# Picking the places of eight tiles at once in the ranking stage of a graph network kernel

## What was changed

The counts of all eight tiles of a group go into one PSUM bank, one bank for each of the two groups of a turn. When the next group begins, after its first window, VectorE makes one product of the eight rows with the eight one-hots and one sum, whose output is the integer places. TensorE signals its count rows once for each group, and waits once for each group for its bank. The masks for the next group no longer stand behind picks.

```diff
-        picked = s.sb("picked", [EP, 2, RG, HI], BF16)
-        place = s.sb("place", [EP, 2, RG], F32)
+        picked = s.sb("picked", [EP, RG, HI], F32)
...
-        count_rows = [s.ps(f"count_rows{b}", [EP, 2, HI]) for b in range(2)]
+        count_rows = [s.ps(f"count_rows{b}", [EP, RG, HI]) for b in range(2)]
...
-                    pool.wait_ge(places_ready, 2 * i + h + 1)
+                    pool.wait_ge(places_ready, 2 * i + h + 3)
...
-            def pick(n, h, u):
-                if u % 2 == 0:
-                    dve.wait_ge(count_rows_ready, n * RG + u + 3)
-                nc.vector.tensor_tensor_reduce(out=picked[:, h, u, :], in0=count_rows[u // 2 % 2][:, u % 2, :],
-                                               in1=oh_hi[:, h, :, u], scale=1.0, scalar=0.0, op0=ALU.mult,
-                                               op1=ALU.add, accum_out=place[:, h, u:u + 1]).then_inc(placed, 1)
+            def pick(n, h, before):
+                dve.wait_ge(count_rows_ready, n + 2)
+                nc.vector.tensor_tensor(picked[:, :, :], count_rows[h][:, :, :],
+                                        oh_hi[:, h].rearrange("p a u -> p u a"), ALU.mult).then_inc(product_ready, 1)
+                dve.wait_ge(product_ready, n + 1)
+                if before is not None:
+                    dve.wait_ge(scattered[h], ALL * before)
+                with nc.allow_low_precision(reason="the sum is taken in float32 and is a whole number under 2 ** 24"):
+                    nc.vector.tensor_reduce(place_i[:, h, :], picked[:, :, :], AX_X, ALU.add
+                                            ).then_inc(places_ready, 1)
...
                         if u == 0:
-
-                            dve.wait_ge(count_rows_ready, n * RG + 1)
-                            dve.wait_ge(placed, n * RG + 4)
+                            if h:
+                                pick(n - 1, 0, i if since >= 1 else None)
+                            elif since >= 1:
+                                pick(n - 1, 1, i - 1 if since >= 2 else None)
+                            dve.wait_ge(count_rows_ready, n + 1)
                             lo_hi(n + 1, 1 - h)
-                        pick(n, h, u)
                         if u == 7:
                             mask(n + 1, 1 - h)
-                    dve.wait_ge(placed, n * RG + RG + 4)
-                    if not first:
-                        dve.wait_ge(scattered[h], ALL * i)
-                    nc.vector.tensor_copy(place_i[:, h, :], place[:, h, :]).then_inc(places_ready, 1)
...
+            pick(NG - 1, 1, NG // 2 - 1)
...
-                if u % 2 == 0:
-                    pe.wait_ge(placed, n * RG + u + 2)
-                out = count_rows[u // 2 % 2][:, u % 2, :]
+                if u == 0:
+                    pe.wait_ge(places_ready, n + 1)
+                out = count_rows[h][:, u, :]
                 nc.tensor.matmul(out, lo_rows_f[:, h, q, v, :], counts[:, u % 2, :], start=True, stop=False)
-                nc.tensor.matmul(out, earlier[:, h, q, v, :], oh_hi[:, h, :, u], start=False,
-                                 stop=True).then_inc(count_rows_ready, 1)
+                last = nc.tensor.matmul(out, earlier[:, h, q, v, :], oh_hi[:, h, :, u], start=False,
+                                        stop=True)
+                if u == RG - 1:
+                    last.then_inc(count_rows_ready, 1)
```

More of the change, by code:

```diff
@@ L323, in rank_and_build @@
         updated = s.sem("updated")
-        placed = s.sem("placed")
+        product_ready = s.sem("product_ready")
         places_ready = s.sem("places_ready")
@@ L421, in _, with turn @@
             dve.wait_ge(iota_ready, 1)
-            dve.sem_inc(placed, 4)
+            dve.sem_inc(places_ready, 2)
             lo_hi(0, 0)
             mask(0, 0)
-            def turn(i, first):
+            def turn(i, since):
                 before, offset = load_ranges(nc, g["win_table"], DVE, i * WT, WT, MOST)
@@ L432, in turn @@
                         if u == 0:
-                            dve.wait_ge(count_rows_ready, n * RG + 1)
-                            dve.wait_ge(placed, n * RG + 4)
+                            if h:
[3 more added lines that the diff above has]
+                            dve.wait_ge(count_rows_ready, n + 1)
                             lo_hi(n + 1, 1 - h)
-                        pick(n, h, u)
                         if u == 7:
                             mask(n + 1, 1 - h)
-                    dve.wait_ge(placed, n * RG + RG + 4)
-                    if not first:
-                        dve.wait_ge(scattered[h], ALL * i)
-                    nc.vector.tensor_copy(place_i[:, h, :], place[:, h, :]).then_inc(places_ready, 1)
-            turn(0, True)
-            with dve.Fori(1, NG // 2) as i:
-                turn(i, False)
+            turn(0, 0)
+            turn(1, 1)
+            with dve.Fori(2, NG // 2) as i:
+                turn(i, 2)
+            pick(NG - 1, 1, NG // 2 - 1)
         @block.scalar
```

## The program it belongs to

```python
def reference(x, src, dst, edge_attr_32, edge_attr_64, edge_weight, ...):
    edge_index = jnp.stack([src, dst])
    h = jnp.maximum(_layernorm(x, axis=-1), 0.0)
    x = x + _L0_gnn_ref(h, edge_index, edge_attr_32, ...)   # segment sum, max, mean over src
    h = jnp.maximum(_layernorm(x, axis=-1), 0.0)
    x = x + _L1_gnn_ref(h, src, dst, L1_gnn_W, L1_gnn_b)
    h = jnp.maximum(_layernorm(x, axis=-1), 0.0)
    x = x + _L2_gnn_ref(h, edge_index, edge_weight, L2_gnn_eps)  # segment_sum(w * x[col], row)
    h = jnp.maximum(_layernorm(x, axis=-1), 0.0)
    x = x + _L3_gnn_ref(h, edge_attr_64, src, dst, ...)
    return x
...
    row = edge_index[0]
    seg_sum = jax.ops.segment_sum(edge_attr, row, num_segments=N)
    seg_max = jax.ops.segment_max(edge_attr, row, num_segments=N)
```

## Baseline

| What | Value |
|---|---|
| Time, median of 3 runs | 7940.66 us (7926.72 to 7977.16) |
| Profiled execution, its own span (the times of the three runs enclose it) | 7948.8 us |
| Whole span, busy | PE 4702.6, DVE 4461.4, POOL 4309.1, ACT 1261.5 us |
| Stage `rank_and_build` | from about 360 to 3,560 us of the span |

### Its profile

One profiled execution on the slowest core, in us unless ns is written; L12 is line 12 of the kernel. 1 busy time (PEld: TensorE's weight loads), 2 busy tenths in 40 slices (PEclk: granted clock), 3 DMA queues, 4 the chain that ended last, 5 costly groups with the idle time before them and its releaser, 6 DMA issues. The chain is left out here.

```text
span 7948.8 us, 124234 instructions
## 1 busy us (share of the span) xinstructions
PE 4702.6 (59%) x28437; PEld 3515.5 (44%) x28438; DVE 4461.4 (56%) x14642; ACT 1261.5 (16%) x4005; POOL 4309.1 (54%) x3463
## 2 busy tenths in 40 slices
PE   6589888888888888860038665532222222209696
PEld 5344455555555555540038555432222222208585
DVE  7878666666666666659532667754444444431313
ACT  0023333333333333330000000000000000000101
POOL 0046667666666667660220678777777777740000
PEclk5578867777776777665569555555555555559898
DMA  0001221211221221136527333332222222219191
GB/s 20 1 11 35 59 38 39 59 38 39 57 40 38 39 58 39 37 74 236 162 112 301 70 81 79 83 73 61 61 61 61 57 62 62 57 22 364 43 372 41
DMA packets 612266, 644.26 MB, mean 81 GB/s; under 512 B 396280, under 2 KB 549008, under 8 KB 576519
## 3 DMA queue, kind: packets, MB, share of 16 engines
q1 hardware_dynamic: 471760, 500.71, 20.1%
q0 software_dynamic: 134272, 89.36, 7.5%
q10 hardware_dynamic: 6118, 53.08, 2.0%
HBM read 425.43 MB, written 213.96 MB: 80 GB/s over the span
## 5 line engine op out<-in xcount | busy, mean ns | idle before, releaser
L374 POOL DMA_INDIRECT sorted_rows<-rows,place_i x1600 | 2093.9, 1309 | 1180.0 <-issue 608.7
L1294 POOL DMA_INDIRECT gathered_rows<-feature_table,gather_index x1600 | 2008.1, 1255 | 518.1 <-issue 473.6
L1372 PE MATMUL block_total<-attr_half,block_hot 125*128 125x65 f32 x4192 | 955.9, 421 | 1554.3 <-DMA attr_half<-in_edge_attr_dram 1544.5
L1372 PEld LDWEIGHTS block_total<-attr_half,block_hot 125*128 125x128 f32 x4192 | 912.7, 331 | 1598.4 <-issue 1391.9
L538 PE MATMUL part<-high,low 125*128 x3612 | 1405.3, 528 | 109.6 <-DVE high L414 103.3
L414 DVE TENSOR_TENSOR high<-iota_g,window_keys 125x1568 f16 x903 | 875.2, 969 | 7.4
L1330 DVE TENSOR_SCALAR block_hot<-iota_f,block_keys 125x128 f32<-125x128 f32 x2096 | 604.3, 352 | 425.2 <-PE block_total L1372 264.8
L526 PE MATMUL count_rows<-counts,lo_rows_f 128*125 128x49 f32 x3200 | 761.4, 328 | 0.0
L538 PEld LDWEIGHTS part<-high,low 125*128 x3612 | 436.8, 121 | 683.6 <-issue 613.6
L395 DVE CUSTOM_DVE_ANT_0 picked<-count_rows,oh_hi 125x49 bf16<-125x49 f32 x1600 | 314.0, 235 | 740.8 <-PE count_rows L527 647.7
L526 PEld LDWEIGHTS count_rows<-counts,lo_rows_f 128*125 128x125 f32 x3200 | 673.5, 260 | 92.4 <-issue 87.3
(11 more groups left out here) (343 smaller groups left out, 5496.3 us busy)
## 6 DMA issues: line engine op xcount, KB each, us to landing
piece_round<-slabs SPq DMA_DIRECT2D x140, 1120.0 KB, 7.2
slabs<-slab SPq DMA_DIRECT2D x20, 3920.0 KB, 19.7
piece_conv<-slabs SPq DMA_DIRECT2D x70, 1120.0 KB, 5.2
attr_half<-in_edge_attr_dram SPq DMA_DIRECT2D x262, 250.0 KB
scanned<-scan_out ACTq DMA_DIRECT2D x10, 4480.0 KB
scanned<-message_sums SPq DMA_DIRECT2D x50, 896.0 KB
sorted_rows<-rows,place_i POOLq DMA_INDIRECT x1600
gathered_rows<-feature_table,gather_index POOLq DMA_INDIRECT x1600
```

What stands on the lines that cost most here:

```text
L374: pool.indirect_dma_start(sorted_rows[:, :], bass.IndirectOffsetOnAxis(ap=place_i[:, h, u:u + 1], axis=0), rows[:, h, u, :], None).then_in ...
L1294: pool.indirect_dma_start(got[b][:, j, :], None, table[:, :], bass.IndirectOffsetOnAxis(ap=index[b][:, j:j + 1], axis=0)).then_inc(gathere ...
L1372: nc.tensor.matmul(total[b][:, :], hot[:, j, :], attr[j // HALF][:, j % HALF, :], start=False, stop=True, skip_group_check=True).then_inc( ...
```

## On the chip

The kernel needs nearly the same time, 0.44% less.

| | Time |
|---|---|
| Before | 7949.49 us, median of 13 runs (7919.82 to 7977.16) |
| After | 7913.23 us, median of 13 runs (7894.32 to 7928.73) |
| Ratio | 0.9956, 95% interval 0.9942 to 0.9971 |
| Profiled execution after, span | 7916.9 us (before: 7948.8 us) |

The account below looks back on a forecast made before the run. The prediction took TensorE to bound the stage and counted only its 173 us of waits for VectorE: 7941 - 150 = 7790 us, range 7710 to 7885.

Parts of the forecast that it names:

- TensorE, not VectorE, bounds the stage.: In the stage's middle 800 us TensorE is busy 651 us, VectorE 505 us; VectorE work taken off is worth nothing itself.
- estimate of 0.53 us each for product and sum: VectorE's 200 products and 200 sums over 392 elements, scaled from the mask's 671 ns for 500 elements, about 210 us.
- The masks and the windows no longer wait behind the picks.: On VectorE, masks start over a microsecond sooner and both window slots fill ahead; TensorE's waits there were 70 and 103 us.
- About 150 of the 173 us back: Of TensorE's waits for VectorE's window operands and masks, 173 us in all, about 150 us were expected back.
- The 233 us of waiting for ScalarE's counts stay, since its order is not touched.: TensorE's wait for ScalarE's counts, 233 us, was expected to stay.
- GpSimd has slack.: GpSimd, busy 539 of 800 us, gets its places some microseconds later in each group but can absorb that.
- The way to a slower kernel: Product and sum, 1.06 us, delay next one-hots in 200 groups: 212 us, only 100 back, 8053 us; slower by over 1%: 0.07.

## Review

### Why the forecast had the side right and the size and the cause wrong

The forecast was 7790 us, 150 us less than before; the change gave 36 us. The main cause of these 36 us is not the picks: it is that a removed buffer of 64 bytes moved the slab by 64 bytes (the slab is the SBUF buffer that collects the windows and that SyncE stores to HBM in halves), and each of the ten stores of its second half became some 4 us shorter. That the side came out right was luck: the step that was to bring the gain brought none that the runs can measure, and the forecast had nothing of the address. With an unused 64-byte buffer that moves only the slab, the old picks ran in 7897.86 us (ratio 0.9935, interval 0.9912 to 0.9958); with the same buffer putting the slab back to its old address, the new picks ran in 7953.12 us (ratio 1.0008, interval 0.9993 to 1.0023). ScalarE's wait for the attribute rows, whose loads SyncE issues only behind the store, went with the address: 158.1 us before, 121.6 us after, 110.8 us with the old picks and the slab moved, 156.1 us with the new picks and the slab put back.

- **TensorE, not VectorE, bounds the stage.** For VectorE this held. Its work for the picks fell from 484 to 281 us (a product of 844 ns and a sum of 561 ns in each of 200 groups), and at the old address the kernel was no faster for it. But GpSimd's scatter helps to bound the stage too (below). The forecast's estimate of 0.53 us each for product and sum was low: together 1.40 us were measured, not 1.06 us.
- **The masks and the windows no longer wait behind the picks.** This held in the trace. TensorE's waits for the window operands and the masks fell from 173 to 34 us.
- **"About 150 of the 173 us back".** This step failed. The waits went and the time did not: TensorE's wait for ScalarE's counts grew by 70 us, its own loop turns by 33 us, and a wait for the next one-hots of 20 us came in. A loop turn without a store of the slab took 28.98 us before and 28.85 us after. The sum took the waits as if each were paid alone; about 120 of the 139 us that went came back as waits that became due at nearly the same time. Moving ScalarE's loads of its window ranges out of the way took another 107 us from the wait for the counts and moved the time by only 2 us (7911.10 us), so the counts were not the one thing behind it either.
- **The 233 us of waiting for ScalarE's counts stay, since its order is not touched.** This missed for the same reason: its order stayed, but TensorE now came sooner and waited longer, 304 us.
- **GpSimd has slack.** Its busy share allows that, but the step missed what its scatter does to others. With the scatter replaced by plain DMAs, rows left unsorted, the changed kernel took 7689.67 us and the old one 7734.32 us. TensorE's signals (the semaphore updates by which the other engines learn that it is done), which had come up to 3 us after its recorded ends, came on time, and the wait for the masks in the old kernel fell from 70 to 14 us without any change to the picks. So about 56 of the 70 us that the forecast booked on VectorE's order went with the scatter.
- **The way to a slower kernel**, the product and the sum ahead of the one-hots, cost 20 us of waits in all, not 212 us.
- **What the forecast did not have** is the address. The diff shows it: a buffer is dropped ahead of others. The trace of before shows the mark: stores of the slab's first and second half, with the same bytes, took 16.8 and 20.1 us until SyncE's next load.

The address also explains why a ratio of 0.9956 could come with nearly unchanged turns: the nine turns measured in the trace with a store of the second half went from 39.13 to 33.78 us, 48 us in all, where the stage became 50 us shorter. What holds a turn without a store near 28.8 us is settled only so far: with the scatter gone it is 26.4 us in the changed kernel, part of it because TensorE's instructions were shorter at a higher granted clock (176.8 against 181.5 ns in the mean, 0.81 against 0.76); how the scatter acts on TensorE's signals stays open.

### What to carry to other kernels

A wait that a trace puts down to one engine is worth only what the next wait behind it leaves; before booking it, look which other releaser is due at the same point, and whether the length of a whole loop turn follows when the wait shrinks. When a change adds or drops a buffer, the buffers allocated behind it can move, as the slab did here by 64 bytes: run a control that holds the addresses, and compare the lengths and packet times of DMAs that the change does not touch, before the gain is given to the idea. Two stores of the same size and form with different lengths in one trace are worth a look by themselves.

### What the runs showed of the hardware

The start of a DMA's pieces in SBUF mattered here. Packets of 640 bytes took a median of 38 ns where they start 192 bytes past a multiple of 256 (the second half in the kernel before and in the changed one with the slab put back), and 32 ns where they start 0, 64 or 128 bytes past one (the first halves of both, and both halves in the kernel after and in the old one with the slab moved). The Trainium skill, "DMA: Bandwidth & Descriptors", section "How a descriptor splits into AXI transactions", says by the vendor's account that a transaction must start at a multiple of 256 bytes, so that the first one of a piece that starts elsewhere is partly unused. By an estimate worked out from that page of the Trainium skill, a packet at 192 needs four transactions and at 0, 64 or 128 three; the trace's medians, 38 and 32 ns, agree with the count of transactions. By the count of 32-byte beats on that page of the Trainium skill the three would differ too (20, 22 and 24 for 0, 64 and 128, by estimate), and of that the medians show nothing. That the transactions are the cause is not shown by a run.

With the scatter from GpSimd, signals of another engine, TensorE, come late: with the indirect DMAs, the recorded semaphore updates of TensorE's comparison came on average some 0.7 us after the recorded end in the kernel before, and with plain DMAs 0.01 us. ScalarE's and VectorE's recorded updates came on time in the same traces, with at most one of each over 0.3 us late between 400 and 3400 us.
